# A selective-scan layer with its feed-forward block on one core: six instead of seven of every sixteen states multiplied by the row of C on GpSimd

## Chip, cores and metric

One core of a Trainium2 chip runs the whole program. The metric is the time of one execution in microseconds on the device: 1133.58 before the change, the median of 3 runs (1131.76 to 1134.14).

## What is computed

The input has 4 sequences of 1024 positions and 256 channels. Every position goes through a Mamba layer with 512 inner channels and 16 states, a residual and a layer norm, then through a feed-forward block (width 1024, relu), a residual and a second layer norm. The part that matters here:

```
x, z  = split(hidden @ in_proj.T);  u = silu(conv4(x))
delta = softplus(u @ x_proj[dt].T @ dt_proj.T + bias)
for every state n of 16 and every channel:
    state = exp(delta * A[n]) * state + delta * u * B[n]    (along the sequence)
    y    += state * C[n]
y = (y + u * D) * silu(z);  out = y @ out_proj.T
```

## The kernel before, in words

**Units and halves.** The 4096 positions are cut into 8 units of 512 (L). Channels lie on the 128 partitions, in four blocks of 128. A unit runs through 32 steps: in its first half the 16 states of channel blocks 0 and 1, in its second half the 16 states of blocks 2 and 3. The last unit is cut along the positions instead: each half has 256 positions of all four blocks. A step is one state n of two blocks, a and b, 1024 elements per partition; there are 256 steps in all.

**One step.** SyncE spreads the row of B (`bbc`) and the row of C (`cbc`) over the partitions. GpSimd makes `dbu = du * bbc` (L423, in the last unit L417). ScalarE makes `dA = exp(delta * A)`, one instruction for each block (L517, last unit L510), in PSUM. VectorE runs the recurrence as two scans (L709, last unit L702). The product with C is then made in one of two places:

- for a state in `POOL_STATES` the scans write `h` in SBUF, and GpSimd multiplies both blocks at once, `gg = h * cbc` (L436);
- for any other state, called an own state, the scans write back into `dA`, and after the second scan VectorE multiplies each block, `gd = dA * cbc` (L737, last unit L731).

TensorE adds either product into `y` by transposing it against the identity (L816): eight matmuls for a `gg`, four for each `gd`. In the units whose state goes on into the next unit (0, 2, 4, 6, and the first half of the last) the last column is kept: by ScalarE from `h` (L492), by VectorE from `dA` (L725).

**Rings.** `dA` has 3 buffers of one block, `dbu` 3 of one step, `h` and `gg` 2, `gd` 4 of one block, `bbc` and `cbc` 4. A `gd` may be written when TensorE has added the `gd` four blocks back in the list of own states:

```
728:  if j >= GD_RING:
729:      dve.wait_ge(s_gd, j - GD_RING + 1)
```

**The order.** Every engine has a written-out queue: a loop over slots q = 0 to 63 of a unit (two slots a step), in which further work stands at slots given in lists at the top of the file. GpSimd, in the slot of step t, issues `dbu` of t and then `gg` of t-2; between them stand `du` (L451, waits for `delta`) and the two powers of the layer norms (L443, L446, wait for VectorE's variances). TensorE adds the `gd` of a block 3 slots after it (ACC_VE) and a `gg` 6 slots after its step (ACC_POOL); around states 12 to 15 of a first half stand the gate's projection at slot 28 (Z_PE) and that of the next unit's `dt` at slot 29 (DT_PE), around those of a second half a gate's projection at 61 and matmuls of the feed-forward block at 57, 58, 60 and 62. ScalarE turns `dt` into softplus from slot 31 on (L592 to L600, two table loads each time); VectorE has its share of it (L755, L761, L767), the gates (L772, L784) and the statistics (L654 to L661).

Of the kernel before, what the change touches and what calls it, by code (L numbers as in the profile page):

```python
# [30 lines left out]
DA_RING, DB_RING, H_RING, GD_RING, GG_RING, B_RING, C_RING = 3, 3, 2, 4, 2, 4, 4  # L31


POOL_STATES = (0, 2, 4, 6, 8, 10, 12)

# [74 lines left out]
def on_pool(t):  # L112

    return t % NS in POOL_STATES


def pool_steps(t):

    return len(POOL_STATES) * (t // NS) + sum(n < t % NS for n in POOL_STATES)

# [913 lines left out]
```

## Time and profile before

| | before |
|---|---|
| median of 3 runs | 1133.58 us (1131.76 to 1134.14) |
| the profiled execution | 1133.7 us |
| its span, first to last instruction | 1131.7 us |
| VectorE busy | 963.3 us, 85% |
| GpSimd busy | 921.7 us, 81% |
| TensorE busy | 918.2 us, 81% |
| ScalarE busy | 750.1 us, 66% |

Times in rows are microseconds from the start of the span unless they say ns. DVE is VectorE, ACT ScalarE, POOL GpSimd, PE TensorE, SP SyncE. A row of the timeline gives start, duration, engine, line, operation, what is written from what, how many instructions were merged, and, in brackets, how long the engine had stood idle before it and what ended that. Durations of neighbours overlap by up to 0.1 us, so the length of a step is read from start to start. Shares over the whole span are means over stretches with different limits.

### The profile page before, as it was taken

Reading aid. Unit: us, or ns where it says so; the run is one execution under the profiler, and the core shown is the slowest. Engines: PE = TensorE matmul, PEld = TensorE weight load, DVE = VectorE, ACT = ScalarE, POOL = GpSimd, SP = SyncE. Lnnn points to the kernel's source line nnn. Section 1 sums busy time; section 2 is a strip of 40 time slices with the busy share of each in tenths; the row PEclk is TensorE's granted clock in tenths of the full one; section 3 lists DMA queues with packets and bytes.
Section 4 is the critical chain, followed back from the end, with each engine's and each line's share of the span. In section 5 each row is a group of like instructions: output and inputs, shape, how many; then the busy total and the mean of one; then the engine's idle time right before and its main releaser. Section 6 shows DMA issues by size and latency. Waiting matters only on the chain. (4 is left out here: it accounts for less than half of the span.)

```text
span 1131.7 us, 14658 instructions
## 1 busy us (share of the span) xinstructions
PE 918.2 (81%) x4416; PEld 660.8 (58%) x4416; DVE 963.3 (85%) x1421; ACT 750.1 (66%) x1378; POOL 921.7 (81%) x446
## 2 busy tenths in 40 slices
PE   7487557995999789996999869996899968688876
PEld 3134444674856566665755656665656756567755
DVE  0279899899998999899998999899998999799930
ACT  2865775578656885488756895589656886476622
POOL 2189799899978899798988899798997899798810
PEclk9788779998899989998999989997999979799988
DMA  5235444544435444553545344453443443232200
GB/s 181 67 103 177 123 149 149 149 153 133 155 112 170 134 145 149 152 158 111 165 124 162 130 158 134 141 180 112 138 150 127 148 137 99 62 94 66 69 10 10
DMA packets 87583, 143.98 MB, mean 127 GB/s; under 512 B 11089, under 2 KB 24913, under 8 KB 87505
## 3 DMA queue, kind: packets, MB, share of 16 engines
q1 hardware_dynamic: 87504, 143.05, 40.7%
q8 instruction: 35, 0.57, 0.2%
q14 instruction: 44, 0.35, 0.1%
HBM read 138.30 MB, written 4.72 MB: 126 GB/s over the span
## 5 line engine op out<-in xcount | busy, mean ns | idle before, releaser
L423 POOL TENSOR_TENSOR dbu<-du,bbc 128x1024 f32<-128x1024 f32 x224 | 524.8, 2366 | 0.0
L517 ACT ACTIVATE dA<-delta,A 128x512 f32<-128x512 f32 x448 | 302.1, 687 | 95.8 <-DVE gd L737 84.9
L436 POOL TENSOR_TENSOR gg<-h,cbc 128x1024 f32<-128x1024 f32 x112 | 264.6, 2363 | 26.7 <-DVE h L709 23.1
L816 PE MATMUL y<-ident,gd 128*128 128x128 f32 x1152 | 180.7, 285 | 29.7 <-DVE gd L737 28.5
L709 DVE TENSOR_TENSOR_SCAN dA<-dA,dbu 128x512 f32<-128x512 f32 x144 | 172.5, 1217 | 18.4 <-ACT dA L517 9.3
L816 PEld LDWEIGHTS y<-ident,gd 128*128 128x128 f32 x1152 | 143.3, 147 | 68.7 <-DVE gd L737 39.4
L737 DVE TENSOR_TENSOR gd<-dA,cbc 128x512 f32<-128x512 f32 x252 | 165.3, 679 | 1.0 <-PE y L816 1.0
L709 DVE TENSOR_TENSOR_SCAN dA<-dA,state,dbu 128x512 f32<-128x512 f32 x108 | 136.2, 1279 | 12.0 <-ACT dA L517 6.6
L709 DVE TENSOR_TENSOR_SCAN h<-dA,dbu 128x512 f32<-128x512 f32 x112 | 133.2, 1210 | 5.7 <-POOL dbu L423 3.7
L816 PE MATMUL y<-ident,gg 128*128 128x128 f32 x896 | 126.6, 288 | 1.0 <-POOL gg L436 1.0
L816 PEld LDWEIGHTS y<-ident,gg 128*128 128x128 f32 x896 | 113.7, 151 | 23.2 <-issue 18.4
L805 PE MATMUL pb<-x1T,w 128*128 128x256 f32 x416 | 107.2, 403 | 19.2 <-ACT hid L628 14.7
L805 PE MATMUL pb<-w,hid 128*128 128x256 f32 x480 | 113.8, 381 | 4.4 <-ACT hid L628 4.4
L709 DVE TENSOR_TENSOR_SCAN h<-dA,state,dbu 128x512 f32<-128x512 f32 x84 | 105.3, 1272 | 3.2 <-ACT dA L517 3.0
L805 PEld LDWEIGHTS pb<-x1T,w 128*128 128x128 f32 x416 | 79.9, 200 | 44.1 <-ACT hid L628 17.8
L805 PEld LDWEIGHTS pb<-w,hid 128*128 128x128 f32 x480 | 87.2, 190 | 18.8 <-ACT hid L628 6.5
L451 POOL TENSOR_TENSOR du<-delta,u 128x512 f32<-128x512 f32 x32 | 40.9, 1277 | 65.6 <-DVE delta L767 65.6
L805 PE MATMUL pb<-woT,zg 128*128 128x256 f32 x256 | 66.5, 406 | 13.5 <-issue 12.7
L417 POOL TENSOR_TENSOR dbu<-du,bbc 128x1024 f32<-128x1024 f32 x32 | 75.0, 2362 | 1.4 <-DVE dA L702 1.3
L932 PE MATMUL pb<-ident,yT 128*128 128x128 f32 x124 | 26.5, 353 | 60.8 <-ACT y L471 55.3
L466 ACT ACTIVATE nm<-nm,rs 128x1 f32<-128x1 f32 x32 | 9.4, 294 | 91.9 <-POOL rs L443 68.3
L510 ACT ACTIVATE dA<-delta,A 128x256 f32<-128x256 f32 x128 | 54.6, 468 | 22.9 <-DVE gd L731 20.0
(146 smaller groups left out, 1472.9 us busy)
## 6 DMA issues: line engine op xcount, KB each, us to landing
bbc<-bc_rows SPq DMA_DIRECT2D x224, 256.0 KB, 3.7
cbc<-bc_rows SPq DMA_DIRECT2D x224, 256.0 KB, 3.5
xT<-in_xT SPq DMA_DIRECT2D x8, 512.0 KB, 3.9
xz<-in_xT SPq DMA_DIRECT2D x8, 512.0 KB, 3.9
out<-y SPq DMA_DIRECT2D x16, 256.0 KB, 3.0
bbc<-bc_rows SPq DMA_DIRECT2D x32, 128.0 KB, 3.2
cbc<-bc_rows SPq DMA_DIRECT2D x32, 128.0 KB, 3.2
w<-in_w SPq DMA_DIRECT2D x2, 1024.0 KB, 7.9
```

Of the source, the lines that this page charges most:

```text
L417: nc.gpsimd.tensor_tensor(dbu[:, t % DB_RING, :].rearrange("p (a l) -> p a l", a=KT), du[:, at:at + 2, :, half * HL:(half + 1) * HL].rearr ...
L423: nc.gpsimd.tensor_tensor(dbu[:, t % DB_RING, :].rearrange("p (a l) -> p a l", a=2), du[:, slot_of(s, 2 * half)], bbc[:, t % B_RING, :].un ...
L436: nc.gpsimd.tensor_tensor(gg[:, j % GG_RING, :].rearrange("p (a l) -> p a l", a=parts), h[:, j % H_RING, :].rearrange("p (a l) -> p a l", ...
L451: nc.gpsimd.tensor_tensor(du[:, at, c % 2, :], delta[:, at, c % 2, :], u[:, at, c % 2, :], ALU.mult).then_inc(s_du, 1)
L466: nc.scalar.activation(nm[:, 0:1], nm[:, 0:1], ACT.Copy, scale=rs[:, 0:1])
L510: step = nc.scalar.activation(dA[:, i % DA_RING, a * HL:(a + 1) * HL], delta[:, slot_of(s, k), a, half * HL:(half + 1) * HL], ACT.Exp, sca ...
L517: nc.scalar.activation(dA[:, i % DA_RING, :], delta[:, slot_of(s, k), b, :], ACT.Exp, scale=A[:, k, n:n + 1]).then_inc(s_da, 1)
L709: nc.vector.tensor_tensor_scan(out, a0, d0, 0.0 if first else state[:, KT * n + k:KT * n + k + 1], ALU.mult, ALU.add).then_inc(s_scan, 1)
L737: nc.vector.tensor_tensor(gd[:, j % GD_RING, :], dA[:, i % DA_RING, :], cbc[:, t % C_RING, :], ALU.mult).then_inc(s_cd, 1)
L805: return nc.tensor.matmul(out, lhsT, rhs, start=start, stop=stop)
L816: step = nc.tensor.matmul(y[:, at[0], at[1]:at[1] + P], src[:, a * width + tb * P:a * width + (tb + 1) * P], ident[:], start=fresh, stop=T ...
L932: last = nc.tensor.transpose(yt_bank(g, half, b)[:, j * P:(j + 1) * P], src, ident[:])
```

## The change

State 12 leaves the list of states that GpSimd multiplies by the row of C. States 11 to 15 of every half are now own states, five in a row, where before there were 11, then 13, 14 and 15.

```diff
-POOL_STATES = (0, 2, 4, 6, 8, 10, 12)
+POOL_STATES = (0, 2, 4, 6, 8, 10)
```

## Rows read from the trace of the kernel before

**Rows 1.** Groups by line and shape: busy, mean ns; idle before and its releasers.

```profile
L436 POOL TENSOR_TENSOR gg<-h,cbc 128x1024 f32<-128x1024 f32 x112 | 264.6, 2363 | 26.7 <-DVE h L709 23.1 <-DVE h L702 3.2
...
L709 DVE TENSOR_TENSOR_SCAN dA<-dA,dbu 128x512 f32<-128x512 f32 x144 | 172.5, 1217 | 18.4 <-ACT dA L517 9.3 <-POOL dbu L423 9.2
L737 DVE TENSOR_TENSOR gd<-dA,cbc 128x512 f32<-128x512 f32 x252 | 165.3, 679 | 1.0 <-PE y L816 1.0
...
L709 DVE TENSOR_TENSOR_SCAN h<-dA,dbu 128x512 f32<-128x512 f32 x112 | 133.2, 1210 | 5.7 <-POOL dbu L423 3.7 <-ACT dA L517 2.1
```

**Rows 2.** Windows: length, busy PE, PEld, DVE, ACT, POOL; all steps; unit 4's first half.

```profile
64.70:1088.40 1023.70, 850.19 (x4245) 623.81 (x4243) 946.47 (x1381) 701.79 (x1301) 906.31 (x424) 0.93 0.43 133
568.42:633.49 65.07, 59.96 (x282) 39.70 (x281) 58.65 (x95) 41.92 (x85) 55.90 (x28) 1.00 0.48 151
```

**Rows 3.** Timeline of VectorE, first half of unit 4: starts of states 12, 13, 14.

```profile
618.20 2.33 DVE L709 TENSOR_TENSOR_SCAN h<-dA,dbu 128x512 f32<-128x512 f32 x2
621.59 2.35 DVE L709 TENSOR_TENSOR_SCAN dA<-dA,dbu 128x512 f32<-128x512 f32 x2 [1.06 <-POOL dbu L423]
...
624.56 0.68 DVE L737 TENSOR_TENSOR gd<-dA,cbc 128x512 f32<-128x512 f32 x1
625.16 1.22 DVE L709 TENSOR_TENSOR_SCAN dA<-dA,dbu 128x512 f32<-128x512 f32 x1
```

**Rows 4.** Timeline of GpSimd over the same stretch.

```profile
619.14 4.66 POOL L423 TENSOR_TENSOR dbu<-du,bbc 128x1024 f32<-128x1024 f32 x2
623.75 2.37 POOL L436 TENSOR_TENSOR gg<-h,cbc 128x1024 f32<-128x1024 f32 x1
```

**Rows 5.** Timeline of TensorE, first half of unit 4, slots 26 to 30.

```profile
625.53 0.60 PE L816 MATMUL y<-ident,gd 128*128 128x128 f32 x4
625.97 1.89 PE L805 MATMUL pb<-x1T,w 128*128 128x256 f32 x8
...
629.85 1.02 PE L805 MATMUL pa<-xd,dtT 128*128 128x512 f32 x2
...
631.58 0.60 PE L816 MATMUL y<-ident,gd 128*128 128x128 f32 x4
```

**Rows 6.** Timeline of VectorE, last product of the first half of unit 0.

```profile
123.61 0.69 DVE L737 TENSOR_TENSOR gd<-dA,cbc 128x512 f32<-128x512 f32 x1 [1.05 <-PE y L816]
```

**Rows 7.** Timeline of ScalarE, VectorE, GpSimd where unit 4's second half begins.

```profile
630.91 0.60 ACT L592 ACTIVATE sp_t<-pa 128x512 f32<-128x512 f32 x1 [0.70 <-PE pa L805]
...
634.96 0.70 DVE L755 SCALAR_TENSOR_TENSOR pa<-pa,sp_t 128x512 f32<-128x512 f32 x1 [0.24 <-ACT pa L599]
...
638.27 0.69 ACT L517 ACTIVATE dA<-delta,A 128x512 f32<-128x512 f32 x1
...
639.00 1.23 DVE L709 TENSOR_TENSOR_SCAN dA<-dA,dbu 128x512 f32<-128x512 f32 x1 [0.46 <-ACT dA L517]
...
642.21 1.27 POOL L451 TENSOR_TENSOR du<-delta,u 128x512 f32<-128x512 f32 x1 [3.00 <-DVE delta L767]
```

**Rows 8.** Timeline of VectorE, second half of unit 4: starts of states 12 and 13.

```profile
681.48 1.21 DVE L709 TENSOR_TENSOR_SCAN h<-dA,dbu 128x512 f32<-128x512 f32 x1
...
684.32 2.32 DVE L709 TENSOR_TENSOR_SCAN dA<-dA,dbu 128x512 f32<-128x512 f32 x2
```

**Rows 9.** Timeline of ScalarE and VectorE where unit 5 begins.

```profile
697.17 0.60 ACT L548 ACTIVATE xs<-pa 128x512 f32<-128x512 f32 x1 [4.51 <-PE pa L805]
...
698.39 1.28 DVE L709 TENSOR_TENSOR_SCAN h<-dA,state,dbu 128x512 f32<-128x512 f32 x1 [0.88 <-ACT dA L517]
```

**Rows 10.** Timeline of GpSimd and VectorE where units 4 and 7 begin.

```profile
571.48 2.35 POOL L436 TENSOR_TENSOR gg<-h,cbc 128x1024 f32<-128x1024 f32 x1 [0.70 <-DVE h L709]
571.58 2.28 DVE L660 TENSOR_SCALAR nm<-mv 128x2 f32<-128x2 f32 x1
...
949.92 6.97 POOL L417 TENSOR_TENSOR dbu<-du,bbc 128x1024 f32<-128x1024 f32 x3
...
956.65 0.27 DVE L660 TENSOR_SCALAR nm<-mv 128x2 f32<-128x2 f32 x1
```

## The prediction

> **What bounds the kernel now.** I read the groups of instructions first. GpSimd makes 112 products of 2.36 us with the row of C, VectorE 252 (and 36 of the last unit's shape) of 0.68 us [rows 1]. The reader is to see how little VectorE waits for GpSimd: the two large groups of scans were idle 9.2 and 3.7 us for `dbu`, 12.9 us of 1131.7, and the products themselves 1.0 us. The table of windows says why: from the first scan to the last, 1023.70 us, VectorE is busy 946.47, so that 77 us of idle time are left, while GpSimd is idle 117 [rows 2]. VectorE paces the steps, and work moved to it from GpSimd is work added to the pacing engine. But it doesn't pace every step, and a sum over the engine would miss that. In the first half of unit 4 TensorE is busy 59.96 of 65.07 us [rows 2], so the third reading is of the timelines of all four engines around state 12, where the change acts, and behind it, where a delay is swallowed or passed on. Units 1 to 6 repeat one pattern; unit 4 stands for them.
>
> **The work that moves.** Each of the 16 halves loses one product of 2.36 us on GpSimd, 38 us of its queue, and gives VectorE two of 0.68. What these cost VectorE is read from neighbouring steps: own state 13 takes 625.16 - 621.59 = 3.57 us from start to start, the two scans of a GpSimd state 2.33 [rows 3], so **1.25 us for each half** (copies of the last column included, where there are any; ScalarE's copy of 0.2 us goes). TensorE still does eight transposes for the state, earlier in its queue. SyncE's next row of C waits for the product that is made earlier now, so no load becomes later. GpSimd has nothing behind the removed product but the next `dbu`. That would be 16 x 1.25 = 20 us if nothing absorbed or added anything.
>
> **First halves of units 1 to 6.** Here state 12 takes 621.59 - 618.20 = 3.39 us, of which 1.06 is a wait for the `dbu` of state 13 [rows 3]. That `dbu` is the first of two that begin at 619.14, and it stands ahead of the removed product, which begins at 623.75 [rows 4]: it comes no sooner. The new products fill the wait, and state 12 grows only to the 3.57 of state 13: +0.2. Two things come behind it.
>
> The first is the ring of four `gd` buffers. The list of own states was 9, 11, 13, 14, 15 and becomes 9, 11, 12, 13, 14, 15; so block b of state 13, which needed the transposes of 9, now needs those of block b of state 11. It would start at 624.56 + 0.2 [rows 3]; TensorE, which is busy without a gap there, makes the transposes of 11b at 625.53, for 0.60 [rows 5], and what such a wait looks like is shown by the last product of unit 0's first half, which stood 1.05 us for TensorE [rows 6]. The new wait is 626.2 - 624.8 = 1.4, and VectorE is **1.65 us late** from state 14 on.
>
> The second is TensorE's order. The eight transposes leave slot 30 and come in slots 27 and 28, ahead of the projection for `dt` in slot 29. Four take 625.97 - 625.53 = 0.44 us [rows 5], so that projection begins at 630.72 and not at 629.85, while the transposes at 631.58 stay where they are. ScalarE had stood 0.70 us for it [rows 7], has no gap from there to the end of the `dA` at 638.96, and so comes 0.87 late. VectorE waits for that chain twice, 0.24 and 0.46 [rows 7]: its own 1.65 less these 0.70 is 0.95, about what ScalarE is late too. From there GpSimd's `du`, which stands 3.00 us for VectorE's `delta` [rows 7], passes the delay on. I take **1.0 us** for each of the six, **6.0** in all; the ends are 0.2 (TensorE has slack after all) and 1.65 (no wait behind it gives anything back).
>
> **First half of unit 0.** TensorE lags more here: the 1.05 us that VectorE stands before its last product [rows 6] are swallowed, and `dt` is late as above. **0.9**; between 0.2 and 1.25.
>
> **Second halves of units 0 to 6.** State 12 takes 684.32 - 681.48 = 2.84 us [rows 8], with a gate of VectorE in it and no wait. The 1.25 us lie bare: 8.75 in seven. At the start of unit 5 the second scan of state 0 waits 0.88 us for `dA`, which stands behind ScalarE's copy of `xs`, idle 4.51 us for TensorE [rows 9]. TensorE only swaps the order of work that it does without a gap, so this moment stays, and 0.88 us are given back; unit 3 begins alike. 8.75 - 1.8 = **7.0**; the ends are 5.0 (two more unit starts give back as much) and 8.75.
>
> **Last unit.** Its first half pays **1.25** bare. State 12 of the second stands before a wait of half a microsecond, and the end of the program follows TensorE's matmuls: **0**, at most 1.25. Then there is a collision. Where unit 4 begins, L660, a `tensor_scalar` of 4 columns, takes 2.28 us: it starts 0.10 us after GpSimd's product of state 0 and ends with it. That product had been waiting for the very scan that L660 follows [rows 10], so the two meet at the start of each of units 2, 3, 4, 5 and 6. At the start of unit 7 it took 0.27: GpSimd was behind, with the last of three `dbu` ending at 956.89 [rows 10]. After the change GpSimd is 2.4 us ahead of that, VectorE 1.25 behind it, the product waits for the scan there too, and L660 is caught: **+2.0**, and 0 if it isn't. The Trainium skill ("Perfetto Trace Analysis", Optimizing Scalar/DVE Operations) warns that GpSimd and VectorE share an SBUF read port, so that moving work between the two might not help. For L660 the trace agrees, with its 2.28 us; whether it holds for the products is a rival below.
>
> **Sum.** 6.0 + 0.9 + 7.0 + 1.25 + 2.0 = 17.1, against the profiled execution's 1133.7 us (span 1131.7 and 2.0 around it), which is the median of the runs, 1133.58, within 0.2: **1151**.
>
> **Rivals.**
> *TensorE has slack.* If its transposes of state 11 are done when VectorE asks, and `dt` is no later, the first halves cost 0.2 each: 1.4 + 7.0 + 1.25 + 2.0 = 11.7, **1145**. For it: ends of matmuls are modelled. Against it: ScalarE's 0.70 us for `dt` [rows 7]. 0.22.
> *Nothing is given back.* 6 x 1.65 + 1.25 + 8.75 + 2.5 + 2.0 = 24.4, **1158**. For it: VectorE is at 92% of the window [rows 2]. Against it: the waits of rows 7 and 9 are there. 0.17.
> *GpSimd paces.* Each half would then start earlier by what its queue loses: the 12.9 us that scans stood for `dbu` [rows 1] go, and the 20 us of products hide in VectorE's 77 us of idle time [rows 2]: **1121**. It decides if that idle time lies between state 12 and the next place where all engines meet, the `delta` of the following half. Against it: GpSimd waits there for VectorE, 3.00 us [rows 7], and the `dbu` that is waited for stands ahead of the removed product [rows 4]. 0.03.
> *The shared port catches the products.* Were each of the 32 new products to wait for the GpSimd instruction in flight, half of 2.36 us on average, 38 us would come on top: 1151 + 38 = **1189**. The 252 there are take 0.68 us in the mean with GpSimd busy four fifths of the time [rows 1, 2]: 0.01. This is what that sentence of the Trainium skill ("Perfetto Trace Analysis", Optimizing Scalar/DVE Operations) would do to the products.
> *No change.* All is absorbed in the waits: **1133.7**, 0.03. That the edit might not do what it says I leave at nothing: it is one tuple from which every queue is generated.
>
> **How the numbers follow.** The forecast has 0.54. Within 0.2%, 2.3 us, is about what a measurement of this kernel can't tell from no change. Slower: 0.54 + 0.22 + 0.17 + 0.01 = 0.94; same 0.03; faster 0.03. The range holds the forecast and the first two rivals with their bounds: 1143 (the first rival, with the collision missed too) to 1158.
>
> **What would show it.** In the changed profile: 96 products on L436 and 320 on L737 and L731 together, of unchanged length. In first halves of units 1 to 6 no wait for `dbu` before state 13, but one of 1.4 us for TensorE before product 13b; ScalarE's wait before L592 longer and the next half's scans 1 us later; in second halves state 12 at about 4.1 us; at the start of unit 5 the wait of 0.88 us all but gone; L660 of unit 7 at 2.3 us. A wait before 13b that is missing speaks for the first rival, a half that grows by 1.65 for the second. I am wrong if second halves don't grow, or if VectorE's idle time falls by over 15 us.

## The result, and the profile after

The changed kernel takes 1151.76 us, the median of 4 runs (1150.49 to 1152.15), against 1132.87 for the kernel before, run beside it (4 runs, 1131.76 to 1134.14): a ratio of 1.0164, with a 95% interval of 1.0147 to 1.0182. It is slower by 19 us. The forecast was 1151 with a range of 1143 to 1158. The profiled execution has a span of 1148.5 us, 16.8 longer than before.

First the groups of instructions of the changed kernel, the columns as in [rows 1]:

```profile
L436 POOL TENSOR_TENSOR gg<-h,cbc 128x1024 f32<-128x1024 f32 x96 | 226.6, 2361 | 45.8 <-DVE h L709 38.9 <-DVE h L702 6.5
...
L709 DVE TENSOR_TENSOR_SCAN dA<-dA,dbu 128x512 f32<-128x512 f32 x160 | 191.5, 1217 | 14.2 <-POOL dbu L423 7.3 <-ACT dA L517 6.9
L737 DVE TENSOR_TENSOR gd<-dA,cbc 128x512 f32<-128x512 f32 x280 | 183.7, 678 | 8.4 <-PE y L816 8.4
...
L709 DVE TENSOR_TENSOR_SCAN h<-dA,dbu 128x512 f32<-128x512 f32 x96 | 113.9, 1208 | 6.7 <-POOL dbu L423 3.7 <-ACT dA L517 2.9
L731 DVE TENSOR_TENSOR gd<-dA,cbc 128x512 f32<-128x512 f32 x40 | 26.1, 677 | 0.0
```

GpSimd makes 96 products and VectorE 280 + 40, as long as they were. GpSimd's idle time before its products grew from 26.7 to 45.8 us: what it was relieved of, it stands. VectorE's waits for `dbu` fell only from 12.9 to 11.0 us, and its products have a new wait, 8.4 us for TensorE in six places, 1.4 each: the first halves of units 1 to 6. The windows, with the columns of [rows 2] and the second half of unit 4 added:

```profile
64.40:1107.10 1042.70, 858.79 (x4245) 628.64 (x4243) 965.36 (x1431) 699.91 (x1292) 870.15 (x408) 0.92 0.41 131
576.30:643.40 67.10, 61.40 (x285) 41.42 (x284) 60.17 (x99) 42.31 (x85) 52.58 (x26) 0.97 0.45 147
643.40:706.70 63.30, 49.50 (x263) 40.08 (x262) 60.40 (x95) 49.12 (x83) 56.20 (x28) 0.87 0.43 137
```

Over all steps VectorE is busy 18.9 us longer, GpSimd 36.2 us shorter, and the stretch is 19.0 us longer; VectorE's idle time, 77.3 us, is the same as before. Now VectorE around states 12 to 14 of the first half of unit 4, beside [rows 3]:

```profile
626.53 2.33 DVE L709 TENSOR_TENSOR_SCAN dA<-dA,dbu 128x512 f32<-128x512 f32 x2
...
630.08 2.33 DVE L709 TENSOR_TENSOR_SCAN dA<-dA,dbu 128x512 f32<-128x512 f32 x2
...
634.53 0.69 DVE L737 TENSOR_TENSOR gd<-dA,cbc 128x512 f32<-128x512 f32 x1 [1.41 <-PE y L816]
635.13 1.22 DVE L709 TENSOR_TENSOR_SCAN dA<-dA,dbu 128x512 f32<-128x512 f32 x1
```

State 12 takes 3.55 us where it took 3.39, and the wait of 1.06 for `dbu` is gone; state 13 takes 5.05 where it took 3.57, with 1.41 us before product 13b. TensorE over the same slots, beside [rows 5]:

```profile
633.82 0.60 PE L816 MATMUL y<-ident,gd 128*128 128x128 f32 x4
...
635.99 1.04 PE L816 MATMUL y<-ident,gd 128*128 128x128 f32 x8
...
639.25 1.02 PE L805 MATMUL pa<-xd,dtT 128*128 128x512 f32 x2
640.11 0.60 PE L816 MATMUL y<-ident,gd 128*128 128x128 f32 x4
```

The transposes of 11b end at 634.42 and product 13b starts 0.11 later. Eight transposes for state 12 now stand ahead of the projection for `dt`, and those of 13b follow it at once. What comes of that at the start of the second half, beside [rows 7]:

```profile
640.31 0.60 ACT L592 ACTIVATE sp_t<-pa 128x512 f32<-128x512 f32 x1 [0.35 <-PE pa L805]
...
644.57 0.67 DVE L755 SCALAR_TENSOR_TENSOR pa<-pa,sp_t 128x512 f32<-128x512 f32 x1
...
648.40 1.23 DVE L709 TENSOR_TENSOR_SCAN dA<-dA,dbu 128x512 f32<-128x512 f32 x1 [0.27 <-ACT dA L517]
...
651.61 1.28 POOL L451 TENSOR_TENSOR du<-delta,u 128x512 f32<-128x512 f32 x1 [2.80 <-DVE delta L767]
```

VectorE no longer waits before L755, and 0.27 instead of 0.46 before the scan: part of its delay is given back. GpSimd's `du` passes the rest on. At the start of unit 5 the second scan, which waited 0.88 us [rows 9], comes without a wait, and ScalarE stands 3.66 us for TensorE instead of 4.51:

```profile
707.44 0.60 ACT L548 ACTIVATE xs<-pa 128x512 f32<-128x512 f32 x1 [3.66 <-PE pa L805]
...
708.65 1.28 DVE L709 TENSOR_TENSOR_SCAN h<-dA,state,dbu 128x512 f32<-128x512 f32 x1
```

And at the start of unit 7, beside [rows 10], GpSimd now waits for the scan, and L660 starts 0.09 us behind its product and is held to its end:

```profile
971.16 2.35 POOL L436 TENSOR_TENSOR gg<-h,cbc 128x1024 f32<-128x1024 f32 x1 [2.12 <-DVE h L702]
971.25 2.28 DVE L660 TENSOR_SCALAR nm<-mv 128x2 f32<-128x2 f32 x1
```

How late VectorE's scans are against the kernel before, worked out from the start of each unit's first scan in both traces (the forecast's terms added up beside it):

| stretch | measured, us | forecast, us |
|---|---|---|
| before the first scan | -0.3 | 0 |
| unit 0 | 2.1 | 0.9 + 1.25 = 2.15 |
| units 1 to 6 | 12.8 | 6.0 + 7.5 - 1.8 = 11.7 |
| unit 7, to the last product | 4.1 | 1.25 + 2.0 = 3.25 |
| from the last product to the end | -1.9 | 0 |
| span | 16.8 | 17.1 |

### The profile page after: what moved, and what is told of

It is laid out like the page before. It is cut to its first block and busy times, and to the rows that moved or that the text cites. A ratio compares the mean times of both kernels' runs of the same rounds, so it can differ in the third digit from the quotient of the medians.

```text
span 1148.5 us, 14683 instructions
## 1 busy us (share of the span) xinstructions
PE 924.6 (81%) x4416; PEld 664.3 (58%) x4416; DVE 982.2 (86%) x1471; ACT 748.2 (65%) x1369; POOL 885.5 (77%) x430
## 5 line engine op out<-in xcount | busy, mean ns | idle before, releaser
L436 POOL TENSOR_TENSOR gg<-h,cbc 128x1024 f32<-128x1024 f32 x96 | 226.6, 2361 | 45.8 <-DVE h L709 38.9
L816 PE MATMUL y<-ident,gd 128*128 128x128 f32 x1280 | 199.6, 286 | 38.9 <-DVE gd L737 36.4
L816 PEld LDWEIGHTS y<-ident,gd 128*128 128x128 f32 x1280 | 160.0, 148 | 87.9 <-DVE gd L737 49.1
L709 DVE TENSOR_TENSOR_SCAN dA<-dA,dbu 128x512 f32<-128x512 f32 x160 | 191.5, 1217 | 14.2 <-POOL dbu L423 7.3
L737 DVE TENSOR_TENSOR gd<-dA,cbc 128x512 f32<-128x512 f32 x280 | 183.7, 678 | 8.4 <-PE y L816 8.4
L709 DVE TENSOR_TENSOR_SCAN dA<-dA,state,dbu 128x512 f32<-128x512 f32 x120 | 151.1, 1277 | 8.4 <-ACT dA L517 4.7
L805 PE MATMUL pb<-x1T,w 128*128 128x256 f32 x416 | 107.3, 404 | 18.9 <-ACT hid L628 14.4
L709 DVE TENSOR_TENSOR_SCAN h<-dA,dbu 128x512 f32<-128x512 f32 x96 | 113.9, 1208 | 6.7 <-POOL dbu L423 3.7
L816 PE MATMUL y<-ident,gg 128*128 128x128 f32 x768 | 113.5, 297 | 0.9 <-POOL gg L436 0.9
L816 PEld LDWEIGHTS y<-ident,gg 128*128 128x128 f32 x768 | 101.8, 156 | 15.1 <-issue 10.8
L709 DVE TENSOR_TENSOR_SCAN h<-dA,state,dbu 128x512 f32<-128x512 f32 x72 | 89.9, 1269 | 3.0 <-ACT dA L517 2.9
L510 ACT ACTIVATE dA<-delta,A 128x256 f32<-128x256 f32 x128 | 54.6, 465 | 26.7 <-DVE gd L731 23.8
```

Source lines behind the costliest of these rows:

```text
L436: nc.gpsimd.tensor_tensor(gg[:, j % GG_RING, :].rearrange("p (a l) -> p a l", a=parts), h[:, j % H_RING, :].rearrange("p (a l) -> p a l", ...
L510: step = nc.scalar.activation(dA[:, i % DA_RING, a * HL:(a + 1) * HL], delta[:, slot_of(s, k), a, half * HL:(half + 1) * HL], ACT.Exp, sca ...
L709: nc.vector.tensor_tensor_scan(out, a0, d0, 0.0 if first else state[:, KT * n + k:KT * n + k + 1], ALU.mult, ALU.add).then_inc(s_scan, 1)
L737: nc.vector.tensor_tensor(gd[:, j % GD_RING, :], dA[:, i % DA_RING, :], cbc[:, t % C_RING, :], ALU.mult).then_inc(s_cd, 1)
L805: return nc.tensor.matmul(out, lhsT, rhs, start=start, stop=stop)
L816: step = nc.tensor.matmul(y[:, at[0], at[1]:at[1] + P], src[:, a * width + tb * P:a * width + (tb + 1) * P], ident[:], start=fresh, stop=T ...
```

## The experiments

My theory was the forecast's: VectorE paces the second halves, where its products lie bare; in first halves they hide in a wait, but the ring and TensorE's order make a new one; and the tiny L660 collides once more. The rivals: GpSimd paces; TensorE has slack; or nothing is given back. Each of eight kernels undoes or does one part. Ratios are against the kernel before on the same chip, with 95% intervals; spans are of profiled executions. The kernel before took 1135.5 us beside e1 to e4 and 1134.6 beside e5 to e8, against 1132.87 beside the changed kernel, so a total set against one from another group is uncertain by up to 3 us. How late the scans are from place to place in two traces shows more, and the readings below go by that.

**GpSimd's relief alone** (e3). State 12 stays with GpSimd, but its product takes only the first 16 columns of each part; the rest of this state's part of the sum is left out.

```diff
+                        done = 16 if t % NS == 12 else width
...
-                            gg[:, j % GG_RING, :].rearrange("p (a l) -> p a l", a=parts),
-                            h[:, j % H_RING, :].rearrange("p (a l) -> p a l", a=parts),
-                            cbc[:, t % C_RING, 0:width].unsqueeze(1).broadcast_to([P, parts, width]),
+                            gg[:, j % GG_RING, :].rearrange("p (a l) -> p a l", a=parts)[:, :, 0:done],
+                            h[:, j % H_RING, :].rearrange("p (a l) -> p a l", a=parts)[:, :, 0:done],
+                            cbc[:, t % C_RING, 0:done].unsqueeze(1).broadcast_to([P, parts, done]),
```

> The kernel before, in which GpSimd's product of state 12 takes only the first 16 columns of each part; the rest of that buffer keeps what an earlier state left there, so this part of the sum over states is not computed. VectorE's work is as before: GpSimd's relief alone. Theory: VectorE doesn't wait for what is shortened, no gain, and where unit 7 begins L660 meets GpSimd's product (+2.0 us): 1133 to 1136. Rival, GpSimd paces: the 12.9 us of waits for dbu go, 1121.

1136.08 us, ratio 1.0011 (1.0000 to 1.0023): no gain. Its first scan of unit 7 comes 0.4 us later than before, all differences up to there being under 1.1 us, and then 2.5 us are lost in that half, 2.0 of them at this collision. GpSimd and VectorE at the start of unit 7 (lines shifted by one):

```profile
956.97 2.35 POOL L437 TENSOR_TENSOR gg<-h,cbc 128x1024 f32<-128x1024 f32 x1 [2.11 <-DVE h L703]
957.07 2.28 DVE L661 TENSOR_SCALAR nm<-mv 128x2 f32<-128x2 f32 x1
```

Taking 2.36 us from GpSimd in each half makes nothing faster, and at unit 7 GpSimd arrives early enough to collide. At the starts of units 2, 4 and 6 the halo copies (L674, here L675; they carry the last three positions of `xs` over to the next unit for the convolution) take 1.43 to 1.44 us, where they took 1.08 to 1.22. The rival that GpSimd paces falls, and the collision is shown to come from the relief, not from VectorE's new work; so are the longer copies.

**First halves and second halves apart** (e6, e7).

```diff
-POOL_STATES = (0, 2, 4, 6, 8, 10)
+POOL_STATES = ((0, 2, 4, 6, 8, 10), (0, 2, 4, 6, 8, 10, 12))
-    return t % NS in POOL_STATES
+    return t % NS in POOL_STATES[t // NS % 2]
```

The diff is that of e6, against the changed kernel, without the count of GpSimd's steps; in e7 the two lists are exchanged.

> The change in first halves alone (second halves keep seven GpSimd states). Theory: 6.0 + 0.9 + 1.25 = 8 us, 1141; the collision at the start of unit 7 doesn't arise, since GpSimd keeps its work in the half before. Rival, VectorE's work lies bare everywhere: 8 x 1.65 = 13, 1146.

> The change in second halves alone. Theory: 7.0 us for units 0 to 6, 0 for unit 7, and the collision at the start of unit 7 with 2.0: 1142. Rival, the products fall into waits: 1133 to 1136.

e6 took 1141.25 us, ratio 1.0058 (1.0035 to 1.0080), e7 1145.06, ratio 1.0093 (1.0073 to 1.0114), both beside 1134.6 for the kernel before. The last product is 8.8 us later than before in e6 and 11.6 in e7; together 20.4, with both changes 18.7, so the two parts nearly add. Neither the 13 us of bare work in first halves nor the free ride in second halves is there. In e7 the scans become 1.1 to 1.3 us later at state 12 of each second half of units 0 to 6, 8.6 in all. That e6 met its expectation is in part luck: between state 11 of a first half and state 2 of the half behind it, its units 1 to 6 lose 1.1 to 1.2 us each, 6.8 in all, unit 0 gains 0.4, and 2.2 come from one halo copy at unit 4's start, which took 1.22 us before and was here held over two of GpSimd's `dbu`, to the end of the second at 572.51:

```profile
569.05 3.49 DVE L674 COPY xs<-xs 128x12 f32<-128x12 f32 x1
```

The collision of L660 is in e7 and not in e6, as expected of who had GpSimd relieved in the half before. L660 at the start of unit 7, first e6, then e7:

```profile
963.75 0.30 DVE L660 TENSOR_SCALAR nm<-mv 128x2 f32<-128x2 f32 x1
```

```profile
965.58 2.28 DVE L660 TENSOR_SCALAR nm<-mv 128x2 f32<-128x2 f32 x1
```

e7 was 3 us above its expectation. Its L661 was caught once more, at 912.6 us for 2.38, a collision that the section on the forecast comes back to. Another 1.6 us arise in unit 6's first half: from 843.0 to 846.4 us TensorE's granted clock was 0.58, four matmuls of the convolution took 3.18 us (1.88 at a clock of 1.00, ten microseconds earlier), ScalarE's copy of `xs` behind them stood 3.29 us for TensorE, and a scan 1.37 us for the `dA` behind that. The rest I haven't traced.

**The ring** (e1).

```diff
-DA_RING, DB_RING, H_RING, GD_RING, GG_RING, B_RING, C_RING = 3, 3, 2, 4, 2, 4, 4
+DA_RING, DB_RING, H_RING, GD_RING, GG_RING, B_RING, C_RING = 3, 3, 2, 6, 2, 4, 4
```

> The changed kernel with six buffers for gd instead of four, so that product 13b of a first half need not wait for the transposes of 11b. Theory: in first halves of units 1 to 6 the wait of 1.4 us before 13b goes, but the projection for dt is still 0.87 us late and VectorE meets ScalarE's late chain at the start of the next half, so only about 0.1 to 0.2 us of each first half come back: 1151, at most 2 us faster than the changed kernel. Rival, the ring's wait is the price of the first halves: six times 1.4 us come back, 1143.

1145.55 us (five of the six runs within 0.6 us, one at 1153.19), ratio 1.0108 (1.0084 to 1.0131), span 1143.4: 5.1 us less than the changed kernel's, between the theory's 2 at most and the rival's 8.4. The place of it decides. Units 1 to 6 gain 2.2 us. Between state 11 of a first half and state 2 of the half behind it, where the ring acts, it is 0.2 to 0.3 each, 1.8 in all, though all six waits of 1.4 are gone (the 280 products on L737 have no idle time left). They reappear where the theory put them, in front of ScalarE's late chain. VectorE at the start of unit 4's second half:

```profile
640.64 0.70 DVE L755 SCALAR_TENSOR_TENSOR pa<-pa,sp_t 128x512 f32<-128x512 f32 x1 [0.96 <-ACT pa L599]
...
644.68 1.23 DVE L709 TENSOR_TENSOR_SCAN dA<-dA,dbu 128x512 f32<-128x512 f32 x1 [0.45 <-ACT dA L517]
```

Those waits are 0.24 and 0.46 in the kernel before [rows 7]. Another 1.4 us come from unit 0, and they are not the ring's: there the changed kernel has no ring wait to lose. They are TensorE's clock. The window of 117 to 122 us, where TensorE makes the gate's projection and the one for `dt`, with the columns of [rows 2] and the granted clock third from the end, first of the changed kernel, then of e1:

```profile
117.00:122.00 5.00, 3.75 (x9) 1.90 (x10) 5.00 (x9) 1.78 (x4) 3.04 (x2) 0.66 0.66 222
```

```profile
117.00:122.00 5.00, 4.59 (x22) 2.82 (x22) 5.00 (x9) 2.48 (x5) 2.36 (x1) 1.00 0.48 166
```

A clock of 1.00 is the upper of the two levels, 2.4 GHz; from 118.3 to 121.0 us the changed kernel had 0.50, the lower, 1.2 GHz. Its gate's four matmuls take 3.38 us, those of e1 1.98. The remaining 1.5 us lie in unit 7 and ahead of the first scan. So of the 5.1 us 1.8 lie where the ring acts.

**TensorE's order alone** (e2). State 12 stays with GpSimd, and only its transposes move, in first halves, from slot 30 to slot 28.

```diff
-                    j = i - ACC_POOL
-                    if j % 2 == 0 and 0 <= j < UNITS * QS and on_pool(j // 2):
+                    for j in pool_adds(i):
...
+ACC_VE, ACC_POOL, EARLY_POOL = 3, 6, 4
...
+    return [j for j, at in ((i - ACC_POOL, ACC_POOL), (i - EARLY_POOL, EARLY_POOL))
+            if j % 2 == 0 and 0 <= j < UNITS * QS and on_pool(j // 2)
+            and at == (EARLY_POOL if j // QS < LAST and j // 2 % SPU == 12 else ACC_POOL)]
```

The last three lines are the function `pool_adds`.

> The kernel before with one thing moved: in first halves TensorE transposes the product of state 12 (still GpSimd's) in slot 28 instead of slot 30, ahead of the projections of the gate and of dt. VectorE and GpSimd do what they did. Theory: dt comes 0.87 us late, ScalarE's chain with it, and each first half of units 0 to 6 costs about 0.8 us: 1133 + 5.6 = 1138 to 1139. Rival, TensorE has slack there or the waits of VectorE swallow it: 1133.

1136.94 us, ratio 1.0015 (1.0003 to 1.0027): slower, but by 1.7 us and not by 5 to 6. TensorE and ScalarE in the first half of unit 4 (lines shifted by seven):

```profile
628.03 1.04 PE L823 MATMUL y<-ident,gg 128*128 128x128 f32 x8
628.90 1.88 PE L812 MATMUL pc<-xz,winT 128*128 128x512 f32 x4
...
631.06 1.02 PE L812 MATMUL pa<-xd,dtT 128*128 128x512 f32 x2
```

```profile
630.82 0.60 ACT L589 ACTIVATE zg<-pc 128x512 f32<-128x512 f32 x1 [1.02 <-PE pc L812]
632.12 0.60 ACT L599 ACTIVATE sp_t<-pa 128x512 f32<-128x512 f32 x1 [0.70 <-PE pa L812]
```

ScalarE waits for TensorE twice. VectorE's scans, 0.3 us late where unit 4's second half begins, are 1.2 late at its end: 0.9. In five of the six second halves of units 1 to 6 the loss is 0.8 to 0.9; in the sixth, unit 5's, it is 0.1, since the kernel before loses time there that this one doesn't (below). So the mechanism and its size for one half are shown. The sum is not what I expected because unit 0 went the other way: its scans became 1.7 us earlier within the unit, and the wait of [rows 6] is gone. That is the clock again. The gate's projection in unit 0 and the window of 117 to 122 us, in the kernel before:

```profile
117.23 2.76 PE L805 MATMUL pc<-xz,winT 128*128 128x512 f32 x4 [3.63 <-DVE zg L772]
```

```profile
117.00:122.00 5.00, 4.77 (x10) 2.35 (x11) 5.00 (x10) 1.29 (x2) 5.00 (x3) 0.66 0.82 240
```

And in e2:

```profile
116.62 1.98 PE L812 MATMUL pc<-xz,winT 128*128 128x512 f32 x4 [0.56 <-DVE zg L779]
```

```profile
117.00:122.00 5.00, 4.26 (x23) 2.58 (x21) 5.00 (x11) 3.27 (x6) 5.00 (x4) 1.00 0.78 259
```

Four matmuls take 1.98 instead of 2.76 us, so the transposes of 13b and `dt` behind them come early enough. Why the clock stayed up I leave open: TensorE had stood 0.56 us ahead of them in e2 and 3.63 before, but 2.99 in e1, where it stayed up too, and 2.56 in the changed kernel, where it didn't. In the ten traces the clock of that window is 1.00 in e1, e2 and e6 and 0.66 to 0.69 in the others; each trace is one execution, so that the edits have a part in it is not shown.

**The collision taken out** (e4, e5). The second part of the statistics moves by one slot, ahead of the second scan of state 0, in the changed kernel (e4) and in the kernel before (e5).

```diff
-F2_PE, R2_DVE = ((30, 31, 33, 35), (57, 58, 60, 62)), ((37, 38), (64, 65))
+F2_PE, R2_DVE = ((30, 31, 33, 35), (57, 58, 60, 62)), ((37, 38), (64, 64))
```

> The changed kernel with the second part of the second norm's statistics (L658 to L661) moved by one slot, ahead of the second scan of state 0 at the start of a unit, so that L660 runs while GpSimd still waits for that scan. Theory: the six collisions of 2.1 us go: 1152 - 12.7 = 1139. Rival, the 2.28 us of L660 stand in the place of another wait: 1150 to 1152.

> The kernel before with the same move of L658 to L661 by one slot. Theory: five collisions of 2.1 us go, at the starts of units 2 to 6: 1133 - 10.5 = 1122.5. Rival, another wait takes their place: 1133.

e4 took 1137.77 us, ratio 1.0023 (1.0010 to 1.0036), with a span of 1136.1, 12.4 less than the changed kernel's (the medians differ by 14.0). At the starts of units 2 to 7 its scans gain 1.9 to 2.1 us each on the changed kernel's, 11.7 in all: the six collisions. Unit 4's start in e4, VectorE and GpSimd:

```profile
575.29 0.17 DVE L660 TENSOR_SCALAR nm<-mv 128x2 f32<-128x2 f32 x1
```

```profile
576.74 2.36 POOL L436 TENSOR_TENSOR gg<-h,cbc 128x1024 f32<-128x1024 f32 x1 [3.57 <-DVE h L709]
```

e5 took 1125.04, ratio 0.9915 (0.9892 to 0.9938), faster than both kernels; its span of 1123.6 is 8.1 less than before, not 10.5. At the starts of units 2 to 6 its scans gain 1.7 to 2.4 us each, 9.7 in all, but new meetings take some of it back: L661 is held at 262.31 us for 2.39 and at 895.99 for 2.38, and L660 of unit 7 for 0.98, where it took 0.27. And in the slot to which L660 moved GpSimd is not always idle. At the start of unit 5, VectorE and GpSimd:

```profile
692.66 1.35 DVE L660 TENSOR_SCALAR nm<-mv 128x2 f32<-128x2 f32 x1
```

```profile
689.31 4.67 POOL L423 TENSOR_TENSOR dbu<-du,bbc 128x1024 f32<-128x1024 f32 x2
```

L660 is held until 694.01 and the `dbu` in flight ends at 693.98.

**The halo copies as well** (e8). The kernel before with the move of e5 and with the copies of L674 on ScalarE.

```diff
+                        if c == 0 and v % 2:
+                            act.wait_ge(s_cp, KT * v)
+                            nc.scalar.activation(xs[:, :, 0:HALO], xs[:, :, L:L + HALO], ACT.Copy).then_inc(s_halo, 1)
-                    else:
-                        nc.vector.tensor_copy(xs[:, :, 0:HALO], xs[:, :, L:L + HALO]).then_inc(s_halo, 1)
```

> The kernel before with L658 to L661 one slot earlier and with the three copies of the halo (L674, 1.1 to 1.2 us each) made by ScalarE instead of VectorE, while it stands for TensorE at the start of a unit. Theory: 10.5 + 3 x 1.1 = 14 us off, 1119. Rival, ScalarE's copies delay its dA, or the statistics meet another instruction of GpSimd: 1123 or more.

1125.47 us, ratio 0.9919 (0.9900 to 0.9938): no better than e5, so the rival holds. The copy is off VectorE, and the wait has only changed its place. Unit 4's start, VectorE and GpSimd (lines shifted by three on VectorE):

```profile
565.44 1.33 DVE L663 TENSOR_SCALAR nm<-mv 128x2 f32<-128x2 f32 x1
```

```profile
559.74 7.01 POOL L423 TENSOR_TENSOR dbu<-du,bbc 128x1024 f32<-128x1024 f32 x3
```

In e5 the copy was held there until 565.26 and L660 then took 0.22; here L660 is held instead, to the end of the last of the three `dbu`, 566.75.

## Why the forecast came out

Its mechanisms hold in the main, and several of its sizes do not: that the sum came within 0.3 us of the span's 16.8 is in part luck, since errors of both signs cancel. Its terms for units 1 to 6, by how late the scans are:

| place | measured, us | forecast, us |
|---|---|---|
| from state 11 of first halves to state 2 of second halves | 6.9 | 6.0 |
| from state 11 of second halves to their end | 8.0 | 7.5 |
| starts of units, up to state 11 | -1.3 | -1.8 |
| a collision in unit 5 that went away | -0.8 | 0 |

Beside these the forecast missed 0.8 us in unit 7 and 1.9 at the end.

- **The bare products.** VectorE's scans of states 12 and 13 in unit 4's second half, beside [rows 8]:

```profile
690.88 1.22 DVE L709 TENSOR_TENSOR_SCAN dA<-dA,dbu 128x512 f32<-128x512 f32 x1
...
695.43 2.33 DVE L709 TENSOR_TENSOR_SCAN dA<-dA,dbu 128x512 f32<-128x512 f32 x2
```

State 12 took 4.55 us, 0.29 of it a wait, against a forecast of about 4.1; in unit 2's second half it took 4.15. That the products lie bare there is shown by e7, which has them in second halves alone and loses 1.1 to 1.3 us at state 12 of each of the seven.
- **First halves.** The wait for `dbu` was filled and the ring's wait came with 1.41 against 1.4, as forecast; e1 shows that removing it alone gives back only 0.2 to 0.3 of it, and e2 that `dt` comes late by the forecast's 0.9 for one half. One sign that I had named was missed: ScalarE's wait before L592 became shorter, 0.35 us instead of 0.70. The forecast let ScalarE be ready as early as before, but ScalarE itself came late: the `dA` ahead of it needed the buffer that VectorE's product of 14a frees, and that product was late behind the wait before 13b:

```profile
638.75 0.69 ACT L517 ACTIVATE dA<-delta,A 128x512 f32<-128x512 f32 x1 [1.72 <-DVE gd L737]
```

L592 started 9.40 us later than before, where the scans had been 8.32 late ahead of state 12: 1.08 in this half, against 0.87. Unit 0's first half cost 1.0 against 0.9, but it seems to hang on the clock: in e1 and e6, with 1.00 from 117 to 122 us, it cost -0.4. Two things that I left out of the sum were seen in units 1 to 6. The halo copies at the starts of units 2, 4 and 6 took 1.43 to 1.44 us instead of 1.08 to 1.22: 0.8 in all, and by e3 a price of GpSimd's relief. And TensorE's granted clock in unit 4's halves was 0.97 and 0.87, where the first had 1.00 before [rows 2] and the second, in the kernel before, this:

```profile
633.49:695.58 62.09, 47.27 (x269) 38.44 (x269) 59.26 (x91) 49.89 (x85) 57.36 (x28) 0.95 0.40 137
```

Unit 4 alone cost 3.2. How much of that is the clock's I have not separated.
- **A collision that went away.** Against these stands unit 5's second half, where the scans gain 1.2 us at state 4 and lose 0.45 of it one state later. In the kernel before, the second `tensor_scalar`, L661, started 0.01 us from a product of GpSimd and was held; in the changed kernel it got away. No forecast from these rows could call that: in the ten traces L661 starts within 0.03 us of a product's start some sixty times, and was held in six. The two instructions in the kernel before:

```profile
776.25 2.38 DVE L661 TENSOR_SCALAR rs<-mv 128x2 f32<-128x2 f32 x1
```

```profile
776.26 2.35 POOL L436 TENSOR_TENSOR gg<-h,cbc 128x1024 f32<-128x1024 f32 x1
```

- **Unit 7.** The collision came as forecast, 2.28 us for L660 and 2.0 of delay, and e3, e6 and e7 show what causes it. (L660 has two columns per partition, 128x2, not the forecast's four.) The unit cost 4.1 against 3.25, mostly since VectorE then waited 2.21 and 3.75 us for TensorE's output projection, where it had waited 0.61 and 4.66.
- **The end.** I took 0 from the last product on, and it gave 1.9 back. All of it is TensorE's and comes with its clock, 1.1 in the last output projection and 0.8 in the transposes and the feed-forward matmuls behind it: over the second eight matmuls of that projection the granted clock was 0.64 before and 1.00 after, and they took 2.77 and 1.73 us. Nothing in the forecast stands for this; it is luck. The pieces of the two chains that ended last, before and then after:

```profile
1099.36 2.77 PE pb L805 x8
```

```profile
1117.98 1.73 PE pb L805 x8
```

The Trainium skill ("SBUF — State Buffer", Who interferes with whom) says that `copy` and `tensor_scalar` can take the port pair that VectorE shares with GpSimd, that whoever issues first keeps it for the whole instruction, and that a VectorE instruction with at most one input in SBUF, outside such modes, does not contend. The runs agree on both sides: L660, L661 and L674, where they are held, end with a GpSimd instruction in every case above, while the products, with one input in PSUM, kept their 678 ns: none of the 320 took over 0.69 us. So the rival of the port, at 1189, had no part in the products and a real one in three instructions of a few columns.

## What to carry to other kernels

Moving work off a busy engine pays only where someone waits for that engine; read the waits of the engine that would take the work, and price its bare steps one by one. A list of steps that grows tightens every ring that is counted along that list: look which older step each buffer now waits for, and what else stands between the moved work and its neighbours in the third engine's queue. And a relieved engine is early: ask which small instruction it then meets.

## What I had not expected of the hardware

A `tensor_scalar` of two columns, 0.17 us when alone, cost 2.28 us wherever it started some 0.1 us behind the start of a GpSimd product of 2.36 us. Taking six such meetings out of the changed kernel was worth 12.4 us of its span, two thirds of what the change cost, though only one of the six was the change's own: five stand in the kernel before. A held copy can even be passed over: in e6 one stood to the end of a `dbu` and then of the next. And taking a held instruction away need not gain anything: in e8 the next one was held to the end of the same GpSimd instruction.
